# Attention loops of a graph network: source numbers copied six steps at once by GpSimd, gathered rows kept by ScalarE

### What is the reference?

```python
def gatv2_layer(x, Wl, bl, Wr, br, att, bias, src, dst, n):      # H = 8 heads, C = 32 channels
    xl = (x @ Wl + bl).reshape(n, H, C)
    xr = (x @ Wr + br).reshape(n, H, C)
    e = jax.nn.leaky_relu(xl[src] + xr[dst], NEG_SLOPE)
    logits = jnp.einsum('ehc,hc->eh', e, att)
    m = jax.ops.segment_max(logits, dst, num_segments=n)
    p = jnp.exp(logits - m[dst])
    denom = jax.ops.segment_sum(p, dst, num_segments=n)
    alpha = p / (denom[dst] + 1e-16)
    out = jax.ops.segment_sum(xl[src] * alpha[:, :, None], dst, num_segments=n)
    return out.mean(axis=1) + bias

h1 = gatv2_layer(x, Wl[0], ...)
x = batchnorm_train(jax.nn.leaky_relu(h1, 0.01) + x, ...)        # three such layers
...
x = _layernorm(x + _L1_gnn_ref(x, edge_weight, edge_attr_3, edge_index, ...))
```

### What does the change do?

GpSimd copies the source numbers of six steps with one instruction, at the end of the six steps before, into the half of `idx` that those don't use. Gathered rows are copied into `xs` by ScalarE, right behind its copy of the transposed rows of the same step; GpSimd's gather waits for that copy before it fills the slot again.

```diff
@@ -495,35 +494,29 @@
 
                 pool.sem_inc(passed, 1)
 
-            def number(k, s):
-
-                nc.gpsimd.tensor_copy(idx[:, s, :], srci[:, bass.ds(k, 1), :].rearrange("p o t -> p (o t)")).then_inc(idx_done, 1)
-
-            rowsets = xs[:].rearrange("p g s q c -> p (g s) q c")
-
-            def keep_rows(t, to, s):
-
-                pool.wait_ge(gat[s], 32 * t + 32)
-                then()
-                nc.gpsimd.tensor_copy(to, xg[:, s, :, P:P + C]).then_inc(xs_done, 1)
-
-            def attention_body(l, i, starts):
+            def numbers(k, half):
+
+                rows = srci[:, bass.ds(k, S6), :] if not isinstance(k, int) else srci[:, k:k + S6, :]
+                nc.gpsimd.tensor_copy(idx[:, half * S6:half * S6 + S6, :], rows).then_inc(idx_done, 1)
+
+            def attention_body(l, i):
                 k0 = i * 2 * S6
+                z0 = pin(pool, l * ZS + k0)
+                m0 = pin(pool, l * NS + k0)
+                copied = pin(pool, l * NUMBERS + i * 2)
                 for s in range(2 * S6):
 
-                    pool.wait_ge(front_done, AHEAD + l * ZS + k0 + s + 1 - S6)
-                    pool.wait_ge(xs_done, AHEAD + l * NS + k0 + s + 1 - S6)
-                    pool.wait_ge(idx_done, AHEAD + l * NUMBERS + k0 + s + 1)
+                    pool.wait_ge(front_done, AHEAD + z0 + s + 1 - S6)
+                    pool.wait_ge(xs_done, AHEAD + m0 + s + 1 - S6)
+                    if s % S6 == 0:
+                        pool.wait_ge(idx_done, AHEAD + copied + s // S6 + 1)
                     for t in range(2):
                         then()
                         nc.gpsimd.indirect_dma_start(
                             out=xg[:, s % S6, t, 2 * C:5 * C], out_offset=None, in_=table,
                             in_offset=bass.IndirectOffsetOnAxis(ap=idx[:, s, t:t + 1], axis=0)).then_inc(gat[s % S6], 16)
-                        if t == 0 and (s >= LAG or not starts):
-                            to = rowsets[:, bass.ds((k0 + (2 * GS + s - LAG)) % (2 * GS), 1), :, 0:C].rearrange("p o q c -> p (o q) c") \
-                                if not starts else rowsets[:, s - LAG, :, 0:C]
-                            keep_rows(l * NBODIES + i * 2 + (s - LAG) // S6, to, (s - LAG) % S6)
-                    number(k0 + s + 2, (s + 2) % (2 * S6))
+                    if s % S6 == S6 - 1:
+                        numbers(k0 + s + 1, 1 - s // S6)
 
             def self_rows(l, m, block, r):
 
...
@@ -544,16 +536,12 @@
             with pool.Fori(0, LAYERS) as l:
                 pool.wait_ge(x_new, l + 1)
                 then()
-                for s in range(2):
-                    number(s, s)
+                numbers(0, 0)
                 pool.wait_ge(tab_new, 48 * (l + 1))
                 then()
-                attention_body(l, 0, True)
+                attention_body(l, 0)
                 with pool.Fori(1, NBODIES // 2) as i:
-                    attention_body(l, i, False)
-                for s in range(S6 - LAG, S6):
-                    keep_rows((l + 1) * NBODIES - 1, rowsets[:, (NS - S6 + s) % (2 * GS), :, 0:C], s)
-
+                    attention_body(l, i)
                 pool.wait_ge(f_g, l + 1)
                 then()
                 for r in range(2):
@@ -869,6 +857,7 @@
             op = nc.scalar
             act.sem_inc(xt_done, AHEAD)
             act.sem_inc(lin_done, AHEAD)
+            act.sem_inc(xs_done, AHEAD)
             act.sem_inc(pm_done, AHEAD)
             act.sem_inc(abs_done, AHEAD)
             act.sem_inc(relu_done, AHEAD)
@@ -894,6 +883,11 @@
                 act.wait_ge(z_done, AHEAD + zk - 1)
                 op.copy(xt[:, r, :].bitcast(F32R), xt_ps(r)[:, 0:PAIR]).then_inc(xt_done, 1)
 
+            def keep_rows(ring, s):
+
+                op.copy(xs[:].rearrange("p g s q c -> p (g s) q c")[:, bass.ds(ring, 1) if not isinstance(ring, int) else slice(ring, ring + 1), :, 0:C].rearrange("p o q c -> p (o q) c"),
+                        xg[:, s % S6, :, P:P + C]).then_inc(xs_done, 1)
+
             def linear(zn, r):
 
                 act.wait_ge(u_done, AHEAD + zn + 1)
@@ -910,6 +904,7 @@
                 k0 = pin(act, (g * BODIES + i) * S6)
                 z0 = pin(act, l * ZS + k0)
                 m0 = pin(act, l * NS + k0 - GS)
+                ring = pin(act, g % 2 * GS + i * S6) if a else None
                 for s in range(S6):
                     if a:
                         linear(z0 + s, s % 2)
@@ -917,10 +912,12 @@
                         weights_of(m0 + (s + 1), k0 + (s + 1 - GS), i, s + 1)
                     if a and (s + 3 < S6 or not ends_group):
                         keep(z0 + (s + 3), s + 3)
+                        keep_rows(ring + (s + 3), s + 3)
 
             def act_group(l, g, a, b, n=BODIES, more_b=0):
                 if a:
                     keep(l * ZS + g * GS + 2, 2)
+                    keep_rows(g % 2 * GS + 2, 2)
                 if b:
                     weights_of(l * NS + (g - 1) * GS, (g - 1) * GS, 0, 0)
                 with act.Fori(0, n - 1) as i:
@@ -932,8 +929,9 @@
             def act_maxima(l, g, more):
                 q = l * GROUPS + g
                 if more:
-                    keep(l * ZS + (g + 1) * GS, 0)
-                    keep(l * ZS + (g + 1) * GS + 1, 1)
+                    for s in range(2):
+                        keep(l * ZS + (g + 1) * GS + s, s)
+                        keep_rows((g + 1) % 2 * GS + s, s)
                 act.wait_ge(c_fx, q + 1)
                 op.activation(fix[:, 2:3], fix[:, 1:2], ACT.Exp).then_inc(c_fe, 1)
                 for j in range(J):
@@ -956,8 +954,9 @@
 
             with act.Fori(0, LAYERS) as l:
                 act.wait_ge(x_new, l + 1)
-                keep(l * ZS, 0)
-                keep(l * ZS + 1, 1)
+                for s in range(2):
+                    keep(l * ZS + s, s)
+                    keep_rows(s, s)
                 act_group(l, 0, True, False)
                 with act.Fori(1, GROUPS - 1) as g:
                     act_maxima(l, g - 1, True)
```

More of the change, by code:

```diff
@@ L63 @@
 AGGS = NS + GROUPS + 1
-NUMBERS = NS + 2
-LAG = 3
+NUMBERS = NBODIES + 1
 AHEAD = 8
@@ L536, in self_rows @@
                     ALU.mult).then_inc(xp_done, 1)
-            pool.sem_inc(xs_done, AHEAD)
             pool.sem_inc(idx_done, AHEAD)
```

### What did one profiled run look like?

The page is one execution under the profiler, slowest core; times in us unless marked ns, Lnnn a source line. Parts: engine busy times, 40 slices in busy tenths (PEclk is TensorE's granted clock), DMA queues, the critical chain, the costliest instruction groups (busy, mean ns, idle before and its releaser), DMA issues.

```text
span 7796.1 us, 162337 instructions
## 1 busy us (share of the span) xinstructions
PE 5979.2 (77%) x29320; PEld 4386.7 (56%) x29321; DVE 5777.4 (74%) x11545; ACT 3390.1 (43%) x10977; POOL 4886.2 (63%) x7291
## 2 busy tenths in 40 slices
PE   0588778887568788887856887888784888988988
PEld 0355555555435555555544555555554667776766
DVE  7577777777647777777765777777777777877877
ACT  0145444455214444454622444444461444444444
POOL 1777777773277777776327777776632666766765
PEclk8689888888668888889966889888895999999999
DMA  2322222221022222222112222222210111111111
GB/s 88 72 49 50 49 49 49 53 49 29 5 59 50 49 49 49 50 52 46 29 15 53 49 49 50 49 52 48 48 25 21 30 30 31 33 32 29 33 30 29
DMA packets 270595, 333.80 MB, mean 43 GB/s; under 512 B 129469, under 2 KB 207518, under 8 KB 270110
## 3 DMA queue, kind: packets, MB, share of 16 engines
q0 software_dynamic: 120704, 164.41, 11.5%
q1 hardware_dynamic: 149790, 168.35, 7.5%
HBM read 314.45 MB, written 18.02 MB: 43 GB/s over the span
## 4 chain that ended last, share of the span: by engine, by line
PE 52%; DVE 16%; issue 14%; DVEq 7%; another core or an unknown queue 5%; POOL 2%; DMA 1%; ACT 1%; POOLq 0%; SPq 0%; ACTq 0%
PE psum L694 16%; PE psum L844 6%; PE psum L830 6%; PE psum L682 5%; PE psum L678 4%; PE psum L667 4%; PE psum L680 3%; PE psum L662 3%; PE psum L847 2%; DVE px L1248 2%; DVE acc L1259 2%; DVEq L1054 2%; DVE u L1229 2%; DVEq L377 2%
## 5 line engine op out<-in xcount | busy, mean ns | idle before, releaser
L519 POOL DMA_INDIRECT xg<-table,idx x2808 | 2875.6, 1024 | 1383.0 <-PE psum L667 535.2
L694 PE MATMUL psum<-px,oh 128*128 128x272 f32 x5616 | 1803.2, 448 | 428.0 <-DVE acc L1259 346.8
L1229 DVE SCALAR_TENSOR_TENSOR u<-psum,atts 128x512 f32<-128x512 f32 x1482 | 1017.2, 686 | 1195.8 <-PE psum L682 619.6
L694 PEld LDWEIGHTS psum<-px,oh 128*128 128x128 f32 x5616 | 1026.6, 203 | 916.3 <-DVE acc L1259 515.6
L678 PE MATMUL psum<-wz_hi,xt 128*128 x2964 | 1369.4, 462 | 57.5 <-ACT xt L955 49.7
L895 ACT CAST xt<-psum 128x256 fp32r<-128x256 f32 x1404 | 518.9, 370 | 1817.3 <-remote 828.7
L574 POOL DMA_INDIRECT xg<-table,idx x936 | 905.7, 968 | 516.4 <-issue 309.8
L662 PE MATMUL psum<-ident,xg 128*128 128x128 f32 x2808 | 645.2, 316 | 614.9 <-ACT xt L895 306.7
L1238 DVE TENSOR_REDUCE lg<-u 128x528 f32 (+1 forms) x1404 | 976.6, 696 | 110.0 <-issue 63.3
L884 ACT ACTIVATE dist<-iota_f,ndloc 128x128 f32<-128x128 f32 x2808 | 975.0, 394 | 45.5 <-PE psum L694 7.5
L1248 DVE TENSOR_TENSOR px<-xs,pg 128x528 f32 (+1 forms) x1404 | 980.9, 699 | 8.9 <-issue 7.6
(11 more groups left out here) (279 smaller groups left out, 7986.3 us busy)
## 6 DMA issues: line engine op xcount, KB each, us to landing
dr<-dlocs SPq DMA_DIRECT2D x468, 192.0 KB
xg<-table,idx POOLq DMA_INDIRECT x3744
at<-w_rows SPq DMA_DIRECT2D x156, 192.0 KB
fl<-flags SPq DMA_DIRECT2D x30, 576.2 KB
flags<-fl SPq DMA_DIRECT2D x10, 576.2 KB, 3.2
table<-hn SPq DMA_DIRECT2D x3, 784.0 KB, 6.4
table<-gate SPq DMA_DIRECT2D x3, 784.0 KB, 10.6
table<-xn SPq DMA_DIRECT2D x3, 784.0 KB, 11.5
```

What stands on the lines that cost most here:

```text
L519: nc.gpsimd.indirect_dma_start(out=xg[:, s % S6, t, 2 * C:5 * C], out_offset=None, in_=table, in_offset=bass.IndirectOffsetOnAxis(ap=idx[: ...
L694: last = pe.matmul(agg_ps(r), oh[:, s % 3, e, :], px[:, s % 3, e, :], start=(e == 0), stop=(e == 1))
L1229: op.scalar_tensor_tensor(u[:, r, :, :, 0:C], z_ps(r, 0, HC).rearrange("p e (h c) -> p e h c", h=H), 0.0, atts[:, bass.ds(l, 1), :].rearra ...
```

### How fast was the old version?

| | before |
|---|---|
| median of 3 runs | 7815.36 us (7774.48 to 7825.18) |
| the profiled execution | 7797.9 us, span 7796.1 us |
| mean granted TensorE clock | 0.865 |
| busy: PE, DVE, ACT, POOL | 77%, 74%, 43%, 63% |
| chain that ended last, by engine | PE 52%, DVE 16%, issue 14% |

### What happened to the run time?

Change in run time: +1.1%.

| | before | after |
|---|---|---|
| median of 10 runs each, same chip | 7809.80 us | 7888.56 us (7854.08 to 7909.57) |
| ratio | | 1.0106 (95% interval 1.0081 to 1.0131) |
| span of the profiled execution | 7796.1 us | 7916.1 us |
| first to last attention step, three layers together | 4939.5 us | 5044.7 us |
| behind the last attention step | 2040.3 us | 2049.2 us |

The kernel became 1.1% slower; 7380 us had been forecast. Of the 120 us between the two profiled spans 105 lie between the first and the last attention step of the three layers (start times of VectorE's `weighted` in the traces).

What follows compares the result with a forecast made beforehand. The prediction took GpSimd as nearly setting the pace of 1404 attention steps, with late transfers stalling ScalarE. Saving 0.31 us a step gave 435 us, so 7815 - 435 gave 7380 us, range 7210 to 7600.

Steps and rivals of the forecast that it cites:

- GpSimd's price: GpSimd's busy time per attention step: 2.57 us before, 2.10 us after, by removing the 270 ns row copy and most number copying.
- GpSimd's lead: In the attention steps, GpSimd nearly sets the pace and seldom has a lead; 59.1 of 141.0 us idle awaits a slot.
- two thirds of 0.47 us over 1404 steps: Attention-step gain from hiding late transfers that stall ScalarE's copy of transposed rows: 0.31 us a step, 435 us in all.
- first group of each layer: Group without weighing work, said to hang on GpSimd; its gain was counted inside the 435 us, with no separate size.
- a later release of the slots: Gather slots freed by ScalarE, up to a step later than by TensorE; six slots should bear it.
- ScalarE's extra 0.2 us: ScalarE's added 64-element copy in each attention step: some 0.2 us, said to fit into its waiting time.
- The other side: Later release and ScalarE's extra 0.2 us on every step's chain, stalls kept: 1404 x 0.1 us, about 7955 us; 0.04 chance.

### Why was the prediction wrong?

The forecast was 7380 us; the kernel went from 7809.80 to 7888.56 us, 1.1% slower.

**Main cause.** Two things, each with a run. The gain didn't come because GpSimd wasn't the limit: in the kernel before, a step's rows had landed 12.3 us (median) before TensorE transposed them. The number of gathers was the limit, through TensorE's semaphore updates, which reach the other engines late while gathers are dense. With one gather a step instead of two the kernel took 6688.96 us, where the kernel before took 8031.19 us on that chip, and the mean lateness fell from 0.92 us (the change) to 0.03. The loss came because a slot of `xg` is freed later, by ScalarE instead of TensorE. With ScalarE's copy kept but the slot freed by TensorE the ratio to the kernel before was 0.9937; with the change it is 1.0106.

**GpSimd's price was right.** It was put at 2.57 us busy a step before and 2.10 after, where 1.97 was measured; the copies fell from 70.6 to 4.9 us in 500 us and a gather from 1030 to 968 ns.

**The step that failed first: GpSimd's lead, and what a wait was for.** The prediction held that GpSimd seldom had a lead, since only 59.1 of its 141.0 us idle were listed as a wait for a slot. In that same trace it had begun the gathers of 5.0 steps, for six slots, when TensorE came to transpose a step's rows, and those rows had long landed (12.3 us). The profile also listed 65.1 us in 500 us in which ScalarE's copy of the transposed rows waited for "remote", and the prediction read that as rows landing late. "Remote" only says that the trace found no releaser. After the change GpSimd waited 124.6 us for ScalarE to free a slot, and this wait grew to 88.7 us. In one such stall after the change the rows of TensorE's next front had landed 8 us earlier, and five TensorE updates arrived within 0.27 us, up to 4 us after the records of their matmuls end. So the sum, two thirds of 0.47 us over 1404 steps, was taken from waits that GpSimd's copies don't end. With all of GpSimd's relief and the slots freed as before, the kernel gained 0.6% (the ratio 0.9937 above), some 50 us of the 435 forecast.

**What the kernel before could have shown.** In the first group of each layer there is no aggregation work: VectorE is busy 59.99 us of 120 there and TensorE 81.97, and yet its 47 steps take 145.9 us in the first layer, 3.10 us a step, near the 3.26 us of the later full groups (from their fourth step on), where VectorE also weighs rows and adds sums (699 and 427 ns more a step) and TensorE also aggregates. A step that takes as long with that much less work is set by something else. The prediction counted this group into its gain, as one that hangs on GpSimd; after the change it took 147.4 us.

**The second step that failed: a later release of the slots should cost nothing.** The prediction allowed it up to a step and counted on the six slots. It came 2.7 us later: from the front to the next gather into the same slot 5.76 us passed instead of 3.06, since ScalarE comes to its copy only after the work that stands ahead of it in its own program. The slots did bear that as far as the rows go: after the change these still landed 9.7 us (median) before their transpose, and at least 3.4 us but for the first four steps of each layer. And yet, with the slot freed only by ScalarE's copy of the transposed rows, and no row copy at all, the ratio was 1.0027, against 0.9950 without that wait. So the release costs by another way than late rows. It goes with later updates of TensorE, by one trace of each kernel: they were 0.92 us late on average in the change and with the later release alone, 0.86 in the kernel before, and 0.83 with ScalarE's copy but the slots freed by TensorE. That the later release bunches the gathers, and the updates come later for it, fits these figures, but isn't shown: no run changed the bunching alone.

**ScalarE's extra 0.2 us was rightly called harmless.** The copy took 247 ns; made from constants, with the slots freed by TensorE, it cost nothing that shows (0.9937, against 0.9950 without any copy; the intervals overlap).

**The other side.** The prediction's way to a slower kernel, 7955 us, was the later release with the stalls kept, at a chance of 4%. Its first half is what happened; it had laid the stalls to late transfers and the copy's time to the chain, and the runs show neither.

**A second reading that fell.** Seen from the two traces alone, the slowdown looked like the work of GpSimd's copies that no longer space the gathers. With those copies put back and ScalarE still keeping the rows the ratio was 1.0097, so their spacing made no difference that shows.

**What stays open.** Why TensorE's updates wait while gathers are dense isn't shown: what of a gather's issue or landing holds them wasn't separated, nor gathers from the rows in them. As the ends of TensorE's records are modelled, the traces also don't tell whether the matmuls end late or only their updates come late. It isn't the bytes: rows of a third of the width gave 8095.53 us against 8031.19 for the kernel before. And of the 1.6% between the change and the change without ScalarE's row copy (1.0106 and 0.9950), the later release alone was shown to bring 0.8%. TensorE's granted clock isn't behind the loss, with 0.87 over the layers before and after; with one gather a step it was 0.94, so a part of what that gained is a faster TensorE.

### What carries over to other kernels?

Before taking work off an engine, look for a stage in which that engine, or its partners, have less to do, and see whether a step gets shorter there; if it doesn't, the limit is elsewhere. Look also at how long before its use a buffer is filled: where that was 12.3 us, as here, relief of the engine that fills it gave 0.6%. A wait whose releaser the profile can't name isn't a wait for data until the data's landing has been looked at. When a copy moves to another engine, price the moment at which it frees its buffer in that engine's own order, and not only its duration: here 0.25 us of copying was free, and the 2.7 us later release by itself cost 0.8%.

### What did the runs show of the hardware?

TensorE's semaphore updates were prompt (0.01 to 0.04 us) with up to two gathers begun by GpSimd in the 5 us before, on average 0.84 us late with three and 1.74 us with four (after the change), while those of ScalarE and VectorE stayed at a median of 0.01 us. TensorE worked on meanwhile, as far as its semaphores let it, and the held updates then came 0.06 to 0.08 us apart. The Trainium skill (SBUF — State Buffer, section SBUF: two separate sides) says that a DMA can't be slowed by a compute instruction, nor the other way round, since their ports are separate. No run here tests the ports. What the runs show is for whole steps: with half of the gathers and all other work the same a step took 2.41 us, with all of them 3.33.
